# Edge-major sums in the attention stage of a graph kernel

## The chip, the cores and the metric

The kernel runs on one core of one Trainium2 chip. The metric is device time in microseconds of one execution. The operands are fp32 except where bf16 is named.

## What is computed

Two graph layers over 6250 nodes and 206,250 edges, sorted by target node. The first, which the change is about, is an attention (8 heads of 16 features) followed by a feed-forward network; the second is a convolution over the same edges. Cut to the attention:

```python
xl = (x @ W_l + b_l).reshape(-1, H, O)          # H = 8, O = 16
xr = (x @ W_r + b_r).reshape(-1, H, O)
ee = (edge_attr @ W_e).reshape(-1, H, O)        # one row of 128 per edge
m = leaky_relu(xl[src] + xr[dst] + ee, 0.2)
logits = einsum('eho,ho->eh', m, att)
lmax = segment_max(logits, dst)
exl = exp(logits - lmax[dst])
alpha = exl / segment_sum(exl, dst)[dst]
out = segment_sum(xl[src] * alpha[:, :, None], dst) + b_att
```

Then layer norms, GELU network, and the convolution over the edges, none of which the change touches.

## The kernel before

The stages follow one another, each with its own blocks of engine programs: `set_up` (node projections xl and xr in batches of 512 nodes, tables, masks), `attention`, `update_nodes`, `convolution`, `finish_nodes`.

**Set-up.** In its first block TensorE projects xl, VectorE adds b_l (L372) and SyncE stores the table. In the second, TensorE projects xr, and ScalarE and VectorE split it into three bf16 parts (L416, L420, L428, L433), which SyncE stores as `xr_parts` (L383) behind a row of constant loads in the same queue (L380). VectorE then makes masks and limits. GpSimd starts the gathers of the first 8 groups here.

**Attention.** Edges are taken in 403 groups of 512 (4 tiles of 128). The program of each engine is one loop of steps k with software pipelining: `live(n)` is work on group k-n. One step does, per engine:

- GpSimd (L160): four indirect DMAs bring the xl rows of 4 x 128 source nodes into a ring of 24 groups. A slot is free when the message of the group 24 back is made. SyncE loads attributes, windows of xr_parts, relative targets and limits.
- VectorE: the edge one-hot `onehotT` of group k (L698); two accumulations of message sums (L716), whose target block number is read into a register by `value_load` (L703); in some steps parts of the segment maximum; the message of group k-19 (L774, L775); last, the leaky sum of group k-1 (L781).
- TensorE: the logits of group k-3 (L602), the sums of group k-1 (below), the message sums (L634, 8 half-products).
- ScalarE: a fifth of the sums of group k-1 (L668), then a node one-hot for the message group (L672 x 4, L675).

The sums are feature-major: features on partitions, edges along the free side of the bank `pre_ps` (2 slots of 512). W_e is stationary and 512 edge attributes stream past it (L613); the xr windows are stationary and the one-hots stream (L617); the gathered rows are turned by four transposes that accumulate into the same bank (L625). ScalarE takes 0.2 of that with 0.2 b_r as bias, VectorE takes max(sum + b_r, fifth) in one operation (L781), and a matmul with a padded block matrix of att gives the logits with heads on partitions, 12 groups stacked over 96 partitions in one bank (L602).

A block of 12 groups shares the segment maximum: steps 4 to 7 behind a block's last group run four scans of 512 columns (L759, L763, L737, L740) and small operations, exp on ScalarE and transposes back (L648). Messages run 19 groups behind (`STEADY`); in the last steps a rule puts up to two messages in a step. Blocks are of 7, then 12, and at the end 8 and 4 groups.

fp32 matmuls are shown as two instructions each (two half-products).

Of the kernel before, what the change touches and what calls it, by code (L numbers as in the profile page):

```python
# [246 lines left out]
def set_up(nc, sb, q, out, acc, ring):  # L247

    with ExitStack() as ctx:
# [24 lines left out]
        att_col = tile("att_col", [P, 1])  # L274
# [4 lines left out]
        xl_projected, rows_ready, xr_projected = sem("xl_projected"), sem("rows_ready"), sem("xr_projected")  # L279
        high_ready, rest_ready, mid_ready, parts_ready = sem("high_ready"), sem("rest_ready"), sem("mid_ready"), sem("parts_ready")  # L280
# [9 lines left out]
        def in_each(name):  # L290
# [20 lines left out]
        with nc.Block() as block:  # L311
            @block.sync
            def _(sp):
# [13 lines left out]
            def _(pe):  # L327
                pe.wait_ge(weights_loaded, 48)
# [14 lines left out]
            def _(pool):  # L343
                pool.memset(sb["ident"][:, :], 0.0).then_inc(masks, 1)
                pool.memset(sb["att_block"][:, :], 1.0).then_inc(masks, 1)
                pool.iota(p_i[:, :], pattern=[[0, 1]], base=0, channel_multiplier=1).then_inc(masks, 1)
                pool.iota(iota_i[:, :], pattern=[[1, P]], base=0, channel_multiplier=0).then_inc(masks, 1)
                pool.wait_ge(masks, 4)
# [3 lines left out]
                pool.affine_select(out=sb["att_block"][:, :], in_=sb["att_block"][:, :], compare_op=ALU.is_ge, fill=0.0,  # L352
                                   base=0, pattern=[[-O, H]], channel_multiplier=1).then_inc(masks, 1)
                pool.wait_ge(masks, 6)
                pool.affine_select(out=sb["att_block"][:, :], in_=sb["att_block"][:, :], compare_op=ALU.is_ge, fill=0.0,
                                   base=O - 1, pattern=[[O, H]], channel_multiplier=-1).then_inc(masks, 1)

            @block.vector
            def _(dve):
# [5 lines left out]
                dve.wait_ge(masks, 7)  # L365
                dve.tensor_copy(sb["iota"][:, :], iota_i[:, :])
                dve.tensor_copy(sb["row"][:, :], p_i[:, :])
                dve.wait_ge(weights_loaded, 48)
# [5 lines left out]
        with nc.Block() as block:  # L374
# [48 lines left out]
            def _(dve):  # L423
                for n in range(BATCHES + 1):
                    if n < BATCHES:
# [17 lines left out]
                dve.tensor_scalar(sb["b_r"][:, 1:2], sb["b_r"][:, 0:1], 0.2, None, ALU.mult)  # L443
# [27 lines left out]
                dve.tensor_scalar(sb["att_block"][:, :], sb["att_block"][:, :], att_col[:, :], None, ALU.mult)  # L471
# [7 lines left out]
def attention(nc, sb, q, out, acc, ring):  # L479

    with ExitStack() as ctx:
# [6 lines left out]
        def sem(name):  # L488
            return ctx.enter_context(nc.semaphore("attn_" + name))
# [15 lines left out]
        leaky = tile("leaky", [P, 2, GE])  # L505
        att_pad = tile("att_pad", [P, 2 * ROWS - H])
# [20 lines left out]
        pre_ready, fifth_ready, leaky_ready, logit_ready = sem("pre_ready"), sem("fifth_ready"), sem("leaky_ready"), sem("logit_ready")  # L527
        far_ready, exp_ready, factor_ready, msg_ready = sem("far_ready"), sem("exp_ready"), sem("factor_ready"), sem("msg_ready")
# [60 lines left out]
        def _(pe):  # L589
            ident = sb["ident"]  # L590
            pe.wait_ge(zeroed, 6)

            def run(wins):
                def body(k, live):
                    if live(3):
                        g = k.back(3)
                        s, j, n = place(g)
                        pe.wait_ge(leaky_ready, g.uses())
                        if j == 0:
                            at_least(pe, max_steps, s.back(1).index(MS))  # L600
                        lo = (B - 1 - j) * H
                        nc.tensor.matmul(logit_ps[0:n * H, s.slot(2), :], att_pad[:, lo:lo + n * H], leaky[:, g.slot(2), :], start=j == 0, stop=j == n - 1).then_inc(logit_ready, 1)  # L602
# [5 lines left out]
                    if live(1):  # L608
# [6 lines left out]
                        if wins == 1:  # L615
                            rows = NARROW * PARTS
                            nc.tensor.matmul(pre_ps[:, g.slot(2), :], xr_win[0:rows, b, 0, 0, :], onehotT[0:rows, g.slot(2), :], start=False, stop=False)  # L617
                        else:
                            for t in range(TG):
                                cols = slice(t * P, (t + 1) * P)  # L620
                                for c in range(PARTS):
                                    nc.tensor.matmul(pre_ps[:, g.slot(2), cols], xr_win[:, b, t, c, :], onehotT[:, g.slot(2), cols], start=False, stop=False)
                        pe.wait_ge(rows_gathered[g.slot(NX)], g.uses(NX, 16 * TG))
                        for t in range(TG):
                            last = nc.tensor.matmul(pre_ps[:, g.slot(2), t * P:(t + 1) * P], xl_rows[:, g.slot(NX), t, :], ident[:, :],  # L625
                                                    is_transpose=True, start=False, stop=t == TG - 1)
# [855 lines left out]
```

## Time and profile before

| | |
|---|---|
| median of 3 runs | 4461.26 us (4459.04 to 4469.61) |
| the profiled execution, its own time | 4447.07 us |
| its span | 4445.3 us |
| busy: TensorE / its weight loads | 3348.3 us (75%) / 2252.8 us (51%) |
| busy: VectorE | 3110.5 us (70%) |
| busy: ScalarE | 1756.0 us (40%) |
| busy: GpSimd | 3223.2 us (73%) |
| set-up until | about 102 us |
| attention until | about 2133 us |
| node update and convolution | the rest |

A share of busy time is a mean over stages with different limits. Engines named PE, PEld, DVE, ACT, POOL, SP in the rows are TensorE, its weight loads, VectorE, ScalarE, GpSimd and SyncE; a q behind the name is that engine's sequencer or DMA queue. A row "start us, duration us" has the duration of one operation from its start to its end; the next one on the same engine may start a little before that end.

### The profile page before, as it was taken

Reading aid. Unit: us, or ns where it says so; the run is one execution under the profiler, and the core shown is the slowest. Engines: PE = TensorE matmul, PEld = TensorE weight load, DVE = VectorE, ACT = ScalarE, POOL = GpSimd, SP = SyncE. Lnnn points to the kernel's source line nnn. Section 1 sums busy time; section 2 is a strip of 40 time slices with the busy share of each in tenths; the row PEclk is TensorE's granted clock in tenths of the full one; section 3 lists DMA queues with packets and bytes.
Section 4 is the critical chain, followed back from the end, with each engine's and each line's share of the span. In section 5 each row is a group of like instructions: output and inputs, shape, how many; then the busy total and the mean of one; then the engine's idle time right before and its main releaser. Section 6 shows DMA issues by size and latency. Waiting matters only on the chain. (4 is left out here: it accounts for less than half of the span.)

```text
span 4445.3 us, 85281 instructions
## 1 busy us (share of the span) xinstructions
PE 3348.3 (75%) x14932; PEld 2252.8 (51%) x14932; DVE 3110.5 (70%) x9402; ACT 1756.0 (40%) x5040; POOL 3223.2 (73%) x3340
## 2 busy tenths in 40 slices
PE   2877777777777777777768778888778777777876
PEld 2444444444444444444545555555555555555555
DVE  4555555555555556556877888888888888888887
ACT  1455555555555555556423222222222222222222
POOL 3777777777777777775557777777777777777774
PEclk7999999999999999999898999999999999999999
DMA  6645555555545555453111222222222222222221
GB/s 192 180 142 142 143 142 141 142 141 143 142 141 142 141 141 142 143 141 95 62 36 50 56 55 55 56 56 56 55 56 56 56 56 55 56 56 55 56 55 51
DMA packets 395329, 430.88 MB, mean 97 GB/s; under 512 B 195075, under 2 KB 286855, under 8 KB 394904
## 3 DMA queue, kind: packets, MB, share of 16 engines
q1 hardware_dynamic: 291576, 216.71, 17.8%
q0 software_dynamic: 103168, 211.49, 16.8%
q14 instruction: 272, 2.23, 0.2%
q8 instruction: 25, 0.41, 0.0%
q10 hardware_dynamic: 288, 0.04, 0.0%
HBM read 411.11 MB, written 16.78 MB: 96 GB/s over the span
## 5 line engine op out<-in xcount | busy, mean ns | idle before, releaser
L160 POOL DMA_INDIRECT ring_rows<-xl,ring_idx x1612 | 1527.3, 947 | 551.5 <-issue 516.3
L207 POOL DMA_INDIRECT ahead_rows<-feat,ahead_idx x1612 | 1558.2, 967 | 503.9 <-issue 500.2
L1160 PE MATMUL conv_sums_ps<-conv_vals,conv_onehot 128*128 128x256 f32 x3224 | 831.4, 402 | 415.1 <-DVE conv_vals L1254 414.4
L1191 ACT ACTIVATE conv_scaled<-conv_w_ps,c_xT 128x64 f32<-128x64 f32 x1612 | 373.4, 314 | 1431.3 <-PE conv_w_ps L1167 1415.8
L1160 PEld LDWEIGHTS conv_sums_ps<-conv_vals,conv_onehot 128*128 128x128 f32 x3224 | 594.4, 194 | 641.6 <-issue 564.0
L781 DVE SCALAR_TENSOR_TENSOR attn_leaky<-attn_pre_ps,c_b_r,attn_fifth 128x512 f32<-128x512 f32 x403 | 302.1, 750 | 674.9 <-ACT attn_fifth L668 648.5
L668 ACT ACTIVATE attn_fifth<-attn_pre_ps,c_b_r 128x512 f32<-128x512 f32 x403 | 276.8, 687 | 920.8 <-PE attn_pre_ps L625 899.3
L625 PE MATMUL attn_pre_ps<-c_ident,ring_rows 128*128 128x128 f32 x1612 | 265.9, 288 | 485.6 <-DMA ring_rows<-xl,ring_idx 485.1
L625 PEld LDWEIGHTS attn_pre_ps<-c_ident,ring_rows 128*128 128x128 f32 x1612 | 174.8, 142 | 759.6 <-DMA ring_rows<-xl,ring_idx 741.8
L672 ACT ACTIVATE attn_far<-c_iota,c_dst_pos 128x128 f32<-128x128 f32 x1612 | 510.2, 390 | 0.6
L1243 DVE TENSOR_TENSOR conv_dots<-ahead_rows,c_xT 128x384 f32<-128x384 f32 x403 | 225.0, 558 | 362.9 <-DMA ahead_rows<-feat,ahead_idx 362.9
L634 PE MATMUL attn_sums_ps<-attn_msg,attn_onehot 128*128 128x136 f32 x3224 | 460.3, 289 | 12.2 <-DVE c_acc_attn L716 6.6
L613 PE MATMUL attn_pre_ps<-c_xT,c_W_e 128*128 128x512 f32 x806 | 423.3, 607 | 43.9 <-DMA attn_xr_win<-xr_parts 43.9
L1167 PE MATMUL conv_w_ps<-c_Wp,conv_hid 128*128 128x256 f32 x1612 | 431.5, 392 | 0.0
L602 PE MATMUL attn_logit_ps<-attn_leaky,attn_att_pad 128*96 128x512 f32 (+2 forms) x806 | 429.0, 614 | 0.0
L634 PEld LDWEIGHTS attn_sums_ps<-attn_msg,attn_onehot 128*128 128x128 f32 x3224 | 420.2, 198 | 15.2 <-issue 9.3
L1216 DVE TENSOR_SCALAR conv_onehot<-c_iota,c_dst_pos 128x128 f32<-128x128 f32 x1612 | 372.1, 321 | 1.6 <-DVE c_acc_conv L1206 0.8
L1167 PEld LDWEIGHTS conv_w_ps<-c_Wp,conv_hid 128*128 128x128 f32 x1612 | 320.0, 199 | 49.2 <-ACT conv_hid L1197 1.3
L675 ACT ACTIVATE attn_onehot<-attn_far,c_one 128x512 f32<-128x512 f32 x403 | 290.8, 722 | 21.6 <-ACT attn_far L672 5.2
L1177 PE MATMUL conv_hid_ps<-ahead_radial,c_mlp 16*128 16x256 f32 x806 | 281.6, 429 | 22.0 <-PEq L788 22.0
L613 PEld LDWEIGHTS attn_pre_ps<-c_xT,c_W_e 128*128 128x128 f32 x806 | 152.3, 194 | 242.7 <-issue 193.6
L775 DVE TENSOR_TENSOR attn_msg<-ring_rows,attn_turn_ps 128x512 f32<-128x512 f32 x403 | 272.0, 675 | 0.0
(168 smaller groups left out, 4370.1 us busy)
## 6 DMA issues: line engine op xcount, KB each, us to landing
c_xT<-in_attrT SPq DMA_DIRECT2D x403, 256.0 KB
attn_rel<-rel_group SPq DMA_DIRECT2D x403, 126.0 KB
ring_rows<-xl,ring_idx POOLq DMA_INDIRECT x1612
ahead_rows<-feat,ahead_idx POOLq DMA_INDIRECT x1612
ahead_radial<-in_radialT SPq DMA_DIRECT2D x806, 8.0 KB
attn_xr_win<-xr_parts SPq DMA_DIRECT2D x403, 31.5 KB
attn_limit<-limit SPq DMA_DIRECT2D x403, 16.0 KB
ahead_idx<-in_src_tiles SPq DMA_DIRECT2D x403, 2.0 KB
```

Source lines behind the costliest of these rows:

```text
L160: pool.indirect_dma_start(self.rows[:, b, t, :], None, self.q["xl"][:, :], bass.IndirectOffsetOnAxis(ap=self.idx[:, s.slot(2), j * TG + t: ...
L207: pool.indirect_dma_start(self.rows[:, k.slot(U), t, :], None, self.q["feat"][:, :], bass.IndirectOffsetOnAxis(ap=self.idx[b][:, t:t + 1], ...
L602: nc.tensor.matmul(logit_ps[0:n * H, s.slot(2), :], att_pad[:, lo:lo + n * H], leaky[:, g.slot(2), :], start=j == 0, stop=j == n - 1).then ...
L613: nc.tensor.matmul(pre_ps[:, g.slot(2), :], sb["W_e"][:, :], attrT[:, b, :], start=True, stop=False)
L625: last = nc.tensor.matmul(pre_ps[:, g.slot(2), t * P:(t + 1) * P], xl_rows[:, g.slot(NX), t, :], ident[:, :], is_transpose=True, start=Fal ...
L634: last = nc.tensor.matmul(to, onehot[:, g.slot(2), t, :], msg[:, g.slot(2), t, :, :].rearrange("p h o -> p (h o)"), start=wins > 1 or t == ...
L672: nc.scalar.activation(far[:, t, :], sb["iota"][:, :], ACT.Abs, bias=sb["dst_pos"][:, bass.ds(g.index(TG, t), 1)], scale=-1.0).then_inc(fa ...
L781: nc.vector.scalar_tensor_tensor(out=leaky[:, z.slot(2), :], in0=pre_ps[:, z.slot(2), :], scalar=sb["b_r"][:, 0:1], in1=fifth[:, z.slot(2) ...
L1160: last = nc.tensor.matmul(to, onehot[:, g.slot(2), t, :], vals[:, g.slot(2), t, :], start=wins > 1 or t == 0, stop=wins > 1 or t == TG - 1)
L1167: last = nc.tensor.matmul(w_ps[:, g.slot(2), c:TG:2, :], hid2[:, g.slot(2), c * P:(c + 1) * P], sb["Wp"][:, :, :], start=True, stop=True)
L1191: nc.scalar.activation(scaled[:, g.slot(2), t, :], w_ps[:, g.slot(2), t, 0:2 * MUL], ACT.Copy, scale=edge4[:, bass.ds(g.index(TG, t), 1), ...
L1216: last = nc.vector.tensor_scalar(onehot[:, g.slot(2), t, :], sb["iota"][:, :], sb["dst_pos"][:, bass.ds(g.index(TG, t), 1)], None, ALU.is_ ...
```

## The change

The sums are made edge-major: edges on partitions, features along the free side.

- TensorE: the tiles of edge attributes are stationary and W_e streams (4 products of 128 columns); the one-hots are stationary and the xr window streams (4 products). The four transposes of gathered rows and the logit matmul are gone. Once a block, four transposes turn the collected logits into the bank that the scans read.
- VectorE: adds the gathered rows to the bank (last in step k, for group k-1, then `added_ready`); in the next step takes the max with ScalarE's fifth (behind the one-hot), multiplies by att (behind the accumulations), and sums each 16 features into a column of `logits` (behind the message). All four write or read `pre_ps`, of which TensorE gets a slot back only after the sum (`summed_ready`).
- ScalarE: the fifth waits for VectorE's add and has no bias.
- Set-up: b_r is loaded as a row over all partitions in the first block, and VectorE adds it to each batch of xr before the split (ScalarE waits for that); att is loaded as a row over all partitions; the column loads and the block matrix of att are gone.

```diff
@@ set_up
+                sp.dma_start(sb["b_r"][:, :], in_each("L0_gnn_b_r")).then_inc(weights_loaded, 16)
...
-                  (att_col[:, :], q["L0_gnn_att"].rearrange("h o -> (h o)").rearrange("(p a) -> p a", a=1)),
+                  (sb["att"][:, :], q["L0_gnn_att"].rearrange("h o -> (h o)").rearrange("(a n) -> a n", a=1).partition_broadcast(P).rearrange("p a n -> p (a n)")),
...
-                  (sb["b_r"][:, 0:1], q["b_r_column"]),
...
-                        act.wait_ge(xr_projected, n + 1)
+                        act.wait_ge(biased_ready, n + 1)
...
+                def bias(n):
+                    dve.wait_ge(xr_projected, n + 1)
+                    here = proj[:, n % 8, :].rearrange("p (t f) -> p t f", f=D)
+                    nc.vector.tensor_tensor(here, here, bc(sb["b_r"][:, :], 1, NB), ALU.add).then_inc(biased_ready, 1)
+                bias(0)
                 for n in range(BATCHES + 1):
+                    if n + 1 < BATCHES:
+                        bias(n + 1)
@@ attention, tensor
-                    if live(3):
...
-                        nc.tensor.matmul(logit_ps[0:n * H, s.slot(2), :], att_pad[:, lo:lo + n * H], leaky[:, g.slot(2), :], start=j == 0, stop=j == n - 1).then_inc(logit_ready, 1)
+                    if closing(k, 3, live):
+                        s, n, g = closing(k, 3, live)
+                        pe.wait_ge(summed_ready, g.uses())
+                        at_least(pe, max_steps, s.back(1).index(MS))
+                        for t in range(TG):
+                            last = nc.tensor.transpose(logit_ps[0:n * H, s.slot(2), t * P:(t + 1) * P], logits[:, s.slot(2), t, 0:n * H], ident[:, :])
+                        last.then_inc(logit_ready, 1)
...
-                        at_least(pe, leaky_ready, g.back(2).uses())
-                        nc.tensor.matmul(pre_ps[:, g.slot(2), :], sb["W_e"][:, :], attrT[:, b, :], start=True, stop=False)
+                        at_least(pe, summed_ready, g.back(2).uses())
+                        for t in range(TG):
+                            nc.tensor.matmul(pre_ps[:, g.slot(2), t * P:(t + 1) * P], attrT[:, b, t * P:(t + 1) * P], sb["W_e"][:, :], start=t == 0, stop=False)
                         pe.wait_ge(onehotT_ready, g.uses())
...
+                                last = nc.tensor.matmul(pre_ps[:, g.slot(2), cols], onehotT[0:rows, g.slot(2), cols], xr_win[0:rows, b, 0, 0, :], start=False, stop=t == TG - 1)
...
-                        pe.wait_ge(rows_gathered[g.slot(NX)], g.uses(NX, 16 * TG))
-                        for t in range(TG):
-                            last = nc.tensor.matmul(pre_ps[:, g.slot(2), t * P:(t + 1) * P], xl_rows[:, g.slot(NX), t, :], ident[:, :],
-                                                    is_transpose=True, start=False, stop=t == TG - 1)
@@ attention, scalar
-                    act.wait_ge(pre_ready, g.uses())
+                    act.wait_ge(added_ready, g.uses())
...
-                    nc.scalar.activation(fifth[:, g.slot(2), :], pre_ps[:, g.slot(2), :], ACT.Identity, scale=0.2, bias=sb["b_r"][:, 1:2]).then_inc(fifth_ready, 1)
+                    nc.scalar.activation(fifth[:, g.slot(2), :], pre_ps[:, g.slot(2), :], ACT.Copy, scale=0.2).then_inc(fifth_ready, 1)
@@ attention, vector (in the order of the body)
+                    if live(2):                       # behind onehotT
+                        y = k.back(2)
+                        here = pre_ps[:, y.slot(2), :]
+                        dve.wait_ge(fifth_ready, y.uses())
+                        nc.vector.tensor_tensor(here, here, fifth[:, y.slot(2), :], ALU.max).then_inc(leaky_ready, 1)
...
+                    if live(2):                       # behind the accumulations
+                        dve.wait_ge(leaky_ready, y.uses())
+                        nc.vector.tensor_tensor(here, here, bc(sb["att"][:, :], 1, TG), ALU.mult).then_inc(weighed_ready, 1)
...
+                    if live(2):                       # behind the message
+                        dve.wait_ge(weighed_ready, y.uses())
+                        nc.vector.reduce_sum(logits[:, s.slot(2), :, j * H:(j + 1) * H], pre_ps[:, y.slot(2), :].rearrange("p (t h o) -> p t h o", t=TG, o=O),
+                                             mybir.AxisListType.X).then_inc(summed_ready, 1)
                     if live(1):
                         z = k.back(1)
-                        dve.wait_ge(fifth_ready, z.uses())
-                        at_least(dve, logit_ready, z.back(2).uses())
-                        nc.vector.scalar_tensor_tensor(out=leaky[:, z.slot(2), :], in0=pre_ps[:, z.slot(2), :], scalar=sb["b_r"][:, 0:1], in1=fifth[:, z.slot(2), :], op0=ALU.add, op1=ALU.max).then_inc(leaky_ready, 1)
+                        dve.wait_ge(pre_ready, z.uses())
+                        dve.wait_ge(rows_gathered[z.slot(NX)], z.uses(NX, 16 * TG))
+                        nc.vector.tensor_tensor(here, here, xl_rows[:, z.slot(NX), :, :].rearrange("p t f -> p (t f)"), ALU.add).then_inc(added_ready, 1)
```

## Rows read from the trace of the kernel before

**Rows 1.** Busy time by stretch; count in brackets, then TensorE clock, DMA share, GB/s.

```profile
170.00:2030.00 1860.00, 1382.55 (x6657) 818.63 (x6657) 1080.54 (x2663) 977.74 (x2294) 1406.98 (x1487) 0.98 0.50 142
...
2090.00:2133.70 43.70, 26.01 (x127) 22.98 (x125) 28.53 (x76) 25.27 (x65) 0.02 (x1) 0.63 0.01 2
2133.70:4445.00 2311.30, 1802.96 (x7488) 1324.75 (x7488) 1877.37 (x6415) 678.09 (x2525) 1694.44 (x1717) 0.96 0.20 55
```

**Rows 2.** Groups by line, attention stretch 1000 to 1481: busy us, mean ns, idle before.

```profile
L160 POOL DMA_INDIRECT ring_rows<-xl,ring_idx x384 | 363.9, 948 | 117.1 <-issue 116.5 <-DVE attn_msg L775 0.6
...
L634 PE MATMUL attn_sums_ps<-attn_msg,attn_onehot 128*128 128x136 f32 x768 | 108.0, 285 | 0.0
L602 PE MATMUL attn_logit_ps<-attn_leaky,attn_att_pad 128*96 128x512 f32 x192 | 101.9, 613 | 0.0
L613 PE MATMUL attn_pre_ps<-c_xT,c_W_e 128*128 128x512 f32 x193 | 100.9, 605 | 0.0
...
L625 PE MATMUL attn_pre_ps<-c_ident,ring_rows 128*128 128x128 f32 x384 | 63.8, 289 | 122.5 <-DMA ring_rows<-xl,ring_idx 122.4
...
L617 PE MATMUL attn_pre_ps<-attn_onehotT,attn_xr_win 126*128 126x512 bf16 x97 | 37.0, 381 | 0.0
```

**Rows 3.** Waits in the same stretch: us in total, times, longest.

```profile
PEld attn_pre_ps L625 <- DMA ring_rows<-xl,ring_idx: 188.4, 93, 3.7
```

**Rows 4.** Timeline of one step: start us, duration us, engine, line.

```profile
1107.84 0.69 ACT L668 ACTIVATE attn_fifth<-attn_pre_ps,c_b_r 128x512 f32<-128x512 f32 x1 [2.49 <-PE attn_pre_ps L625]
...
1108.56 0.75 DVE L781 SCALAR_TENSOR_TENSOR attn_leaky<-attn_pre_ps,c_b_r,attn_fifth 128x512 f32<-128x512 f32 x1 [2.15 <-ACT attn_fifth L668]
...
1109.22 0.34 DVE L698 TENSOR_SCALAR attn_onehotT<-attn_rel,c_window_row 126x512 bf16<-126x512 bf16 x1
...
1109.68 0.36 DVE L716 SCALAR_TENSOR_TENSOR c_acc_attn<-attn_sums_ps,c_keep,c_acc_attn 128x136 f32 x1
1109.72 0.72 ACT L675 ACTIVATE attn_onehot<-attn_far,c_one 128x512 f32<-128x512 f32 x1
...
1109.96 0.35 DVE L716 SCALAR_TENSOR_TENSOR c_acc_attn<-attn_sums_ps,c_pass_on,c_acc_attn 128x136 f32 x1
1110.22 0.20 DVE L774 COPY attn_msg<-attn_turn_ps 128x32 f32<-128x32 f32 x1
...
1110.32 0.68 DVE L775 TENSOR_TENSOR attn_msg<-ring_rows,attn_turn_ps 128x512 f32<-128x512 f32 x1
```

**Rows 5.** Timeline of a step in which VectorE came to L781 late.

```profile
1149.36 0.74 DVE L781 SCALAR_TENSOR_TENSOR attn_leaky<-attn_pre_ps,c_b_r,attn_fifth 128x512 f32<-128x512 f32 x1
...
1150.28 0.35 DVE L716 SCALAR_TENSOR_TENSOR c_acc_attn<-attn_sums_ps,c_keep,c_acc_attn 128x136 f32 x1
```

**Rows 6.** Line L703, VectorE's sequencer: count, ns min/median/max, first and last start.

```profile
L703 DVEq TENSOR_LOAD <-c_tile_block x96: 302/306/314, 1003.8 to 1479.0; - x96
```

**Rows 7.** Timeline, set-up: 512-element VectorE operations on PSUM, end to end.

```profile
38.78 0.69 DVE L428 TENSOR_TENSOR set_proj<-set_proj,set_parts 128x512 f32<-128x512 f32 x1
...
39.38 0.68 DVE L433 TENSOR_TENSOR set_parts<-set_proj,set_parts 128x512 bf16<-128x512 f32 x1
```

**Rows 8.** Timeline, set-up: the longest reduction of the kernel before.

```profile
85.62 0.55 DVE L452 TENSOR_REDUCE set_widest<-set_span 1x1 f32<-1x403 f32 x1
```

**Rows 9.** Groups by line, set-up stretch 20 to 29.

```profile
L334 PE MATMUL set_proj<-c_W_l,c_xT 128*128 128x128 f32 x78 | 8.9, 275 | 0.0
```

**Rows 10.** Groups by line, attention's last stretch 2110 to 2128.

```profile
L634 PE MATMUL attn_sums_ps<-attn_msg,attn_onehot 128*128 128x136 f32 x56 | 11.9, 392 | 6.9 <-DVE c_acc_attn L716 4.9 <-ACT attn_onehot L675 2.0
```

**Rows 11.** Timeline, set-up: DMA issues of the SyncE queue.

```profile
44.37 3.13 SPq L380 DMA_DIRECT2D c_b_r<-in_b_r_column  x1
...
48.03 27.27 SPq L383 DMA_DIRECT2D xr_parts<-set_parts  x13
```

**Rows 12.** Timeline, attention's start: first gather, first matmul pair.

```profile
102.79 0.94 POOL L160 DMA_INDIRECT ring_rows<-xl,ring_idx  x1 [28.75 <-POOLq L374]
...
108.06 2.07 PE L613 MATMUL attn_pre_ps<-c_xT,c_W_e 128*128 128x512 f32 x2 [43.90 <-DMA attn_xr_win<-xr_parts]
```

More of the change, by code:

```diff
@@ L327, in _ @@
             def _(pe):
[L328 removed]
+                pe.wait_ge(weights_loaded, 64)
                 for n in range(BATCHES):
@@ L611, in body @@
                         pe.wait_ge(attr_xr_loaded[b], g.uses(ND, 16 * (1 + wins)))
-                        at_least(pe, leaky_ready, g.back(2).uses())
-                        nc.tensor.matmul(pre_ps[:, g.slot(2), :], sb["W_e"][:, :], attrT[:, b, :], start=True, stop=False)
+                        at_least(pe, summed_ready, g.back(2).uses())
+                        for t in range(TG):
+                            nc.tensor.matmul(pre_ps[:, g.slot(2), t * P:(t + 1) * P], attrT[:, b, t * P:(t + 1) * P], sb["W_e"][:, :], start=t == 0, stop=False)
                         pe.wait_ge(onehotT_ready, g.uses())
[L615 to L618, printed above, removed]
-                            for t in range(TG):
-                                cols = slice(t * P, (t + 1) * P)
-                                for c in range(PARTS):
-                                    nc.tensor.matmul(pre_ps[:, g.slot(2), cols], xr_win[:, b, t, c, :], onehotT[:, g.slot(2), cols], start=False, stop=False)
-                        pe.wait_ge(rows_gathered[g.slot(NX)], g.uses(NX, 16 * TG))
-                        for t in range(TG):
-                            last = nc.tensor.matmul(pre_ps[:, g.slot(2), t * P:(t + 1) * P], xl_rows[:, g.slot(NX), t, :], ident[:, :],
-                                                    is_transpose=True, start=False, stop=t == TG - 1)
+                        for t in range(TG):
+                            cols = slice(t * P, (t + 1) * P)
+                            if wins == 1:
+                                rows = NARROW * PARTS
+                                last = nc.tensor.matmul(pre_ps[:, g.slot(2), cols], onehotT[0:rows, g.slot(2), cols], xr_win[0:rows, b, 0, 0, :], start=False, stop=t == TG - 1)
+                            else:
+                                for c in range(PARTS):
+                                    last = nc.tensor.matmul(pre_ps[:, g.slot(2), cols], onehotT[:, g.slot(2), cols], xr_win[:, b, t, c, :], start=False, stop=t == TG - 1 and c == PARTS - 1)
                         last.then_inc(pre_ready, 1)
@@ L717, in body @@
                                                                op0=ALU.mult, op1=ALU.add).then_inc(acc_steps, 1)
+                    if live(2):
+                        y = k.back(2)
+                        here = pre_ps[:, y.slot(2), :].rearrange("p (t f) -> p t f", f=D)
+                        dve.wait_ge(leaky_ready, y.uses())
+                        nc.vector.tensor_tensor(here, here, bc(sb["att"][:, :], 1, TG), ALU.mult).then_inc(weighed_ready, 1)
                     if closing(k, 7, live):
@@ L776, in body @@
                                                 bc(weights, 3, O), ALU.mult).then_inc(msg_ready, 1)
+                    if live(2):
+                        y = k.back(2)
+                        s, j, _ = place(y)
+                        if j == 0:
+                            at_least(dve, logit_ready, s.back(2).uses())
+                        dve.wait_ge(weighed_ready, y.uses())
+                        nc.vector.reduce_sum(logits[:, s.slot(2), :, j * H:(j + 1) * H], pre_ps[:, y.slot(2), :].rearrange("p (t h o) -> p t h o", t=TG, o=O),
+                                             mybir.AxisListType.X).then_inc(summed_ready, 1)
                     if live(1):
                         z = k.back(1)
[L779 to L781 removed]
+                        here = pre_ps[:, z.slot(2), :]
+                        dve.wait_ge(pre_ready, z.uses())
+                        dve.wait_ge(rows_gathered[z.slot(NX)], z.uses(NX, 16 * TG))
+                        nc.vector.tensor_tensor(here, here, xl_rows[:, z.slot(NX), :, :].rearrange("p t f -> p (t f)"), ALU.add).then_inc(added_ready, 1)
                 steps(dve, G, PEEL, U, TAIL, body, sum(LAST))
@@ L1452 @@
     arrays = {k: np.ascontiguousarray(v) for k, v in a.items()
-              if k.startswith("L0") and k[len("L0_gnn_"):] not in NODE_ROWS + ("b1", "b_r")}
+              if k.startswith("L0") and k[len("L0_gnn_"):] not in NODE_ROWS + ("b1",)}
     arrays |= {
```

40 lines of the change are left out of this document (11 added, 29 removed).

## Prediction

> **What bounds the kernel now.** I read the profile's page first for the stages and each engine's share, then the busy times by stretch, then groups, waits and the timeline of one attention step. The change touches set-up and attention; from 2133.7 us on (2,311 us of the span) nothing of it is left [rows 1].
>
> Attention goes through 403 groups of 512 edges, and each step gathers four tiles of rows on GpSimd. In the steady stretch 170 to 2030 GpSimd starts 1,487 gathers in 1,860 us: 1.25 us each, 5.00 us a step [rows 1]. One gather is 0.948 us long, and the idle time before the next is put down to issue alone, 116.5 of 117.1 us [rows 2]: GpSimd waits for nobody. TensorE waits for the gathered rows instead, 188 us in 481 on its weight loads [rows 3]. So attention runs at 5.00 us a step by the gather queue. The other engines have room: TensorE is busy 1,382.6 of 1,860 us, VectorE 1,080.5, which is 2.91 us a step [rows 1]. A change that only unloads TensorE buys nothing in this stretch. What counts is whether VectorE, which gets the work, stays under 5.00.
>
> **TensorE, part by part.** Removed: the logit matmul, 101.9 us over 96 steps or 1.06 us a step, and the four transposes of L625, 0.66 us [rows 2]. Kept in amount, with the operands' roles exchanged: W_e, now four products of 128 columns. The same shape in set-up takes 8.9 us for 78 half-products, 0.114 each [rows 9], so 8 of them are 0.91 us, against 1.05 now (100.9 over 96) [rows 2]. The one-hots become four products; they cost between today's 0.38 in all and four times that if each paid what one long one does [rows 2]; I take 0.5, since in L334 the loads of weights are covered too. The message sums stay at 1.12 us (108.0 over 96) [rows 2]. That makes 2.5 us a step, plus four transposes once in 12 steps. At half clock it is about 5, still off the path (see the rivals).
>
> **VectorE, part by part.** Removed: L781. Added each step: the add of gathered rows, the max, the product with att, the sum over 16, all over 512 elements with an operand in PSUM. The nearest rows for the first three are L428 and L433, 0.69 and 0.68 us long, but the second starts 0.60 after the first [rows 7]. So one costs the engine 0.60 when work follows and 0.69 when somebody waits for its end. The reduction has no row of its size. The longest is 0.55 for 403 elements [rows 8]; below, that is its price; above, scaled in full to 512, it is 0.70. I take 0.69 long and 0.60 to the next start, as the tensor operations.
>
> The order in the code is what costs more than the busy time. The add of group k-1 ends step k. ScalarE's scaled copy then needs it, and the max at the head of step k+1 needs ScalarE. Only the edge one-hot, 0.34 us [rows 4], lies between. Counted from the add's start:
> - add 0.69, hand-over 0.03 (ScalarE's 1107.84 + 0.69 to VectorE's 1108.56), ScalarE 0.69, hand-over 0.03 [rows 4]: the max starts at 1.45 (rounded up). The engine is idle about 0.5 of it.
> - Behind the max, L703 reads a block number into a register before L716 can be issued, and the sequencer reaches it only once the max has been released. Today L716 starts 1.12 us after an L781 that had waited (1108.56 to 1109.68) [rows 4], but 0.92 after one that came late and found its input there (1149.36 to 1150.28) [rows 5]. The first figure is thus the register's path, not the engine's; the load alone is 0.306 us [rows 6]. L698's issue, today in between, falls away, so a bit less than 1.12. I take 1.00; bounds 0.60 (hidden wholly, the engine's own pace) and 1.12.
> - L716 twice, 0.28 and 0.26; the product 0.60; L774 0.10 [rows 4]; L775 0.60; the reduction 0.60; then the next add.
> Sum: 1.45 + 1.00 + 0.54 + 0.60 + 0.10 + 0.60 + 0.60 = 4.89 us.
>
> To this come the block-end scans and small operations, which don't change. Today a step without them keeps VectorE occupied from 1108.56 to 1111.00 less a hole of 0.12, 2.32 us [rows 4]; the mean is 2.91 [rows 1]; the difference, 0.59, with short waits, is 0.62 a step. Total 5.51 us against the gathers' 5.00. VectorE becomes the bound, and the gathers then wait for it: a ring slot comes free with its message, 24 groups on, while messages lag 19, so they stay five groups ahead, and their latency is covered.
>
> The Trainium skill, "VectorE: DVE Perf Modes", section "The DRAIN you can't avoid", says that the next operation doesn't start until the one before has emptied the pipe. Rows 7 show it starting 0.09 us before the end, so here the rule doesn't hold for such pairs. By the rule each operation would cost its whole length, and the step would be about 0.5 us longer.
>
> **Beginning and end.** Where no messages are made (the first 19 steps), a step is 1.45 + 0.73 (the product waits for the max's end) + 0.73 + 0.60 = 3.5 us. VectorE starts about 3 us after the first matmul pair at 108.06 [rows 12], so it reaches step 19 at 111 + 19 x 3.5 + 7 (scans of the first block, 12 x 0.6) = 185. The gathers have that group by 102.8 + 12 x 5.0 + 2 = 165, which is when it is worked on today. So 18 to 20 us are lost before the steady part; I take 18. From there 384 steps at +0.51 are 195 us. In the last 12 steps the rule for messages puts 17 instead of 12: five more at 0.10 + 0.60 + 0.54 and part of a register read, 7 us. What follows the last group (43.7 us from 2090 on) [rows 1] has no new work and stays.
>
> **Set-up.** The column load of b_r holds the SyncE queue 3.13 us, and the stores of xr_parts are queued behind it [rows 11]; it goes, which can gain up to 3.1. The bias adds are 13 x 0.60 = 7.8 us on VectorE, hidden while it waits for those stores and lost if they aren't. The row of b_r must land before the first matmul, under 1 us. Between -3 and +6; I take -1.
>
> **Sum.** 18 + 195 + 7 - 1 = +219 us. Against the profiled execution, span 4445.3 and own time 4447.1, that gives 4,664 and 4,666. The median of the three runs is 14 us above that execution; a median afterwards should be 4461.3 + 219 = 4,680. Its own range: a step of 5.36 to 5.70 (the register path 0.15 shorter, or two operations 0.1 dearer) is 4,620 to 4,755.
>
> **Rivals.**
> - L703 is hidden behind the max (the register path costs nothing beyond 0.60). For it: 0.92 in the fed case [rows 5]. Against it: the max is always a waiting instruction in the new order. Step 5.11, 384 x 0.11 = 42, with the ends 66: about 4,525. Chance 0.12, a third of it for something half-way, near 4,600.
> - The operations are dearer than 0.60: a reduction in groups of 16 above 0.70, products written back into PSUM that must empty, further waits between four dependent operations. Each 0.1 us a step is 38 us. Six operations at full length add 0.5, 200 us: 4,880. (The Trainium skill's section on the DRAIN, named above, would have it so.) Against it, rows 7 are just such an operation, in place in PSUM. Chance 0.15, of it 0.03 for the whole 0.5, mostly 4,755 to 4,850.
> - TensorE falls to 1.2 GHz and joins the chain. In attention it is now granted 0.98 of 2.4 GHz at 74% busy; in the tail, with gaps, 0.63 [rows 1]. After the change it is busy 2.5 of 5.5 us. At the low level the message sums are 11.9 x 8/56 = 1.70 us even in that mixed tail [rows 10], the whole 4.8 to 5.3. Its sums must wait for ScalarE's one-hot (the scaled copy at 0.72 to 1.41 of the count above, then 1.9 more [rows 4]), but VectorE needs them only a step later. So the clock may well fall; that this costs time takes more than 5.5 us of TensorE work. Then 5.9 a step: 4,830. Chance 0.05.
> - Not slower. Both waits on VectorE vanish: if ScalarE's 0.69 were covered and L703 too, the step would be 0.60 x 5 + 0.54 + 0.10 + 0.27 (one-hot) + 0.62 = 4.53, under 5.00, and the gather queue would still set the pace: about 4,461. It decides at a step of 5.00, so 0.51 us of the 0.9 us of waits must be wrong. The data dependency add, ScalarE, max leaves no room that I see. Chance 0.05, of it 0.01 for a gain from set-up.
> The forecast keeps 0.63.
>
> **From cases to numbers.** A change under 0.3% (13 us) can't be told from none here. Slower by more: 0.94; within: 0.05; faster: 0.01. The range 4,560 to 4,800 holds the forecast (0.63), the half-way case (0.04), two thirds of the dearer one (0.10) and a cheap case of the clock (0.02): 0.79.
>
> **What would show it.** In the steady stretch: steps of 5.5 us; VectorE's busy share from 58% to about 84%; GpSimd idle for L775's release, not issue; TensorE no longer waiting for gathered rows; ScalarE's L668 released by VectorE's add; the max idle about 0.5 us for ScalarE, and L716 about 0.3 to 0.4 for issue. A max that starts at once after the one-hot breaks the first step; an L716 0.60 after the max breaks the second; a reduction of 1 us breaks the price; gathers still bound by issue break the whole.

## The result

The changed kernel takes 4703.39 us (median of 8 runs, 4699.09 to 4705.69) against 4465.87 for the kernel before in the same comparison (8 runs, 4459.04 to 4469.61): ratio 1.0532, 95% interval 1.0521 to 1.0544. It is 237.5 us slower; forecast were 4,680 and +219.

The profiled execution has a span of 4704.9 us. Busy time of the changed kernel in its steady stretch (columns as in [rows 1]: TensorE, its weight loads, VectorE, ScalarE, GpSimd, each with its count, then TensorE clock, DMA share, GB/s):

```profile
170.00:2030.00 1860.00, 1279.01 (x7133) 1136.42 (x7131) 1567.87 (x3410) 848.72 (x2062) 1275.53 (x1346) 0.71 0.46 129
```

The steady stretch of 1,860 us now holds 1,346 gathers instead of 1,487 [rows 1], so a step is 5.53 us instead of 5.00. VectorE is busy 84% of it, TensorE 69%, at a granted clock of 0.71 of 2.4 GHz instead of 0.98, so partly at its low level.

Its groups in the stretch 1000 to 1481, the ones that answer to [rows 2] (86 steps here, 96 before; busy us, mean ns, idle before):

```profile
L160 POOL DMA_INDIRECT ring_rows<-xl,ring_idx x345 | 327.1, 948 | 154.8 <-issue 94.2 <-DVE attn_msg L777 60.6
L629 PE MATMUL attn_sums_ps<-attn_msg,attn_onehot 128*128 128x136 f32 x688 | 149.4, 381 | 91.2 <-ACT attn_onehot L670 78.3 <-DVE c_acc_attn L713 12.5
L612 PE MATMUL attn_pre_ps<-c_W_e,c_xT 128*128 128x128 f32 x690 | 142.5, 372 | 48.6 <-DVE attn_logits L785 48.5
```

And its waits there (us in total, times, longest), to be set beside [rows 3]:

```profile
ACT attn_fifth L663 <- DVE attn_pre_ps L792: 250.1, 87, 5.2
...
POOL ring_rows L160 <- DVE attn_msg L777: 60.6, 38, 3.1
...
DVE attn_pre_ps L695 <- ACT attn_fifth L663: 33.7, 82, 0.5
DVE c_acc_attn L713 <- issue: 26.7, 75, 0.7
```

TensorE's wait for gathered rows is gone. GpSimd, which waited for nobody, now waits 60.6 us for VectorE's message; the other 94.2 us of its idle time are still issue, the short gap ahead of most gathers. VectorE waits for ScalarE in 82 of 86 steps and for issue ahead of L713 in 75.

One step on the timeline, to be read against [rows 4]. It goes from one add (L792) to the next; a second step up to its own next add follows:

```profile
1105.22 0.69 DVE L792 TENSOR_TENSOR attn_pre_ps<-attn_pre_ps,ring_rows 128x512 f32<-128x512 f32 x1
...
1105.45 1.13 PE L612 MATMUL attn_pre_ps<-c_W_e,c_xT 128*128 128x128 f32 x8 [0.40 <-DVE attn_logits L785]
...
1105.82 0.34 DVE L690 TENSOR_SCALAR attn_onehotT<-attn_rel,c_window_row 126x512 bf16<-126x512 bf16 x1
...
1105.94 0.60 ACT L663 ACTIVATE attn_fifth<-attn_pre_ps 128x512 f32<-128x512 f32 x1 [2.32 <-DVE attn_pre_ps L792]
...
1106.58 0.70 DVE L695 TENSOR_TENSOR attn_pre_ps<-attn_pre_ps,attn_fifth 128x512 f32<-128x512 f32 x1 [0.42 <-ACT attn_fifth L663]
...
1107.62 0.36 DVE L713 SCALAR_TENSOR_TENSOR c_acc_attn<-attn_sums_ps,c_keep,c_acc_attn 128x136 f32 x1 [0.35 <-issue]
...
1107.90 0.35 DVE L713 SCALAR_TENSOR_TENSOR c_acc_attn<-attn_sums_ps,c_pass_on,c_acc_attn 128x136 f32 x1
1108.17 0.69 DVE L720 TENSOR_TENSOR attn_pre_ps<-attn_pre_ps,c_att 128x512 f32<-128x512 f32 x1
...
1108.77 0.20 DVE L776 COPY attn_msg<-attn_turn_ps 128x32 f32<-128x32 f32 x1
...
1108.86 0.68 DVE L777 TENSOR_TENSOR attn_msg<-ring_rows,attn_turn_ps 128x512 f32<-128x512 f32 x1
...
1109.46 0.68 DVE L785 TENSOR_REDUCE attn_logits<-attn_pre_ps 128x32 f32<-128x512 f32 x1
...
1110.06 0.69 DVE L792 TENSOR_TENSOR attn_pre_ps<-attn_pre_ps,ring_rows 128x512 f32<-128x512 f32 x1
...
1110.29 2.05 PE L612 MATMUL attn_pre_ps<-c_W_e,c_xT 128*128 128x128 f32 x8 [0.37 <-DVE attn_logits L785]
...
1111.41 0.70 DVE L695 TENSOR_TENSOR attn_pre_ps<-attn_pre_ps,attn_fifth 128x512 f32<-128x512 f32 x1 [0.41 <-ACT attn_fifth L663]
...
1114.89 0.69 DVE L792 TENSOR_TENSOR attn_pre_ps<-attn_pre_ps,ring_rows 128x512 f32<-128x512 f32 x1
```

Add to add is 4.84 us. The max (L695) starts 0.42 us after the one-hot (L690) is done, 0.04 after ScalarE's copy; L713 starts 1.04 after the max; from there on operation follows operation at about 0.60, 0.27 or 0.10 without a gap.

### The profile page after: what moved, and what is told of

Its sections match the earlier page's. It is cut to its first block and busy times, and to the rows that moved or that the text cites. A ratio compares the mean times of both kernels' runs of the same rounds, so it can differ in the third digit from the quotient of the medians.

```text
span 4704.9 us, 89154 instructions
## 1 busy us (share of the span) xinstructions
PE 3408.1 (72%) x16281; PEld 2748.8 (58%) x16281; DVE 3827.9 (81%) x10620; ACT 1722.8 (37%) x5040; POOL 3232.8 (69%) x3337
## 5 line engine op out<-in xcount | busy, mean ns | idle before, releaser
L1171 PE MATMUL conv_sums_ps<-conv_vals,conv_onehot 128*128 128x256 f32 x3224 | 842.2, 406 | 408.8 <-DVE conv_vals L1265 407.4
L629 PE MATMUL attn_sums_ps<-attn_msg,attn_onehot 128*128 128x136 f32 x3224 | 686.7, 377 | 422.8 <-ACT attn_onehot L670 347.3
L629 PEld LDWEIGHTS attn_sums_ps<-attn_msg,attn_onehot 128*128 128x128 f32 x3224 | 585.4, 264 | 501.0 <-DVE c_acc_attn L713 429.2
L612 PE MATMUL attn_pre_ps<-c_W_e,c_xT 128*128 128x128 f32 x3224 | 672.7, 375 | 278.5 <-DVE attn_logits L785 231.8
L612 PEld LDWEIGHTS attn_pre_ps<-c_W_e,c_xT 128*128 128x128 f32 x3224 | 597.4, 277 | 327.3 <-issue 241.0
L663 ACT ACTIVATE attn_fifth<-attn_pre_ps 128x512 f32<-128x512 f32 x403 | 240.9, 598 | 1200.2 <-DVE attn_pre_ps L792 1200.2
L695 DVE TENSOR_TENSOR attn_pre_ps<-attn_pre_ps,attn_fifth 128x512 f32<-128x512 f32 x403 | 281.9, 699 | 158.2 <-ACT attn_fifth L663 157.1
L720 DVE TENSOR_TENSOR attn_pre_ps<-attn_pre_ps,c_att 128x512 f32<-128x512 f32 x403 | 278.4, 691 | 0.8
L792 DVE TENSOR_TENSOR attn_pre_ps<-attn_pre_ps,ring_rows 128x512 f32<-128x512 f32 x403 | 276.9, 687 | 0.6 <-PE attn_pre_ps L618 0.6
L785 DVE TENSOR_REDUCE attn_logits<-attn_pre_ps 128x32 f32<-128x512 f32 x403 | 274.6, 681 | 0.4
```

The source lines that it names most:

```text
L612: nc.tensor.matmul(pre_ps[:, g.slot(2), t * P:(t + 1) * P], attrT[:, b, t * P:(t + 1) * P], sb["W_e"][:, :], start=t == 0, stop=False)
L629: last = nc.tensor.matmul(to, onehot[:, g.slot(2), t, :], msg[:, g.slot(2), t, :, :].rearrange("p h o -> p (h o)"), start=wins > 1 or t == ...
L695: nc.vector.tensor_tensor(here, here, fifth[:, y.slot(2), :], ALU.max).then_inc(leaky_ready, 1)
L1171: last = nc.tensor.matmul(to, onehot[:, g.slot(2), t, :], vals[:, g.slot(2), t, :], start=wins > 1 or t == 0, stop=wins > 1 or t == TG - 1)
```

## The experiments

Each comparison is with the kernel before on the same chip. On the chips of the experiments that kernel took about 4439 us, not 4466, so ratios are what to compare; absolute times differ by 0.6%. In the traces part of that lies behind attention: the untouched stages take 2302.6 to 2307.0 us in the eight experiments, 2311.6 in the kernel before and 2325.2 in the changed one (start of the next stage to the end of the span). Where two times are close, the start of the next stage in the traces says more about attention.

**1. The add moved ahead of message and reduction.** No work is removed.

```diff
@@ attention, vector
+                    if live(1):   # the add with its two waits, as it stood at the end of the body
...
+                        nc.vector.tensor_tensor(here, here, xl_rows[...], ALU.add).then_inc(added_ready, 1)
                     for g in messages(k, 0, live):
...
                     if live(2):   # reduce_sum
...
-                    if live(1):
...
-                        nc.vector.tensor_tensor(here, here, xl_rows[...], ALU.add).then_inc(added_ready, 1)
```

> The changed kernel, with VectorE's add of gathered rows moved ahead of the message and the sum over 16, so that ScalarE's 0.60 us copy runs under those two (1.2 us). No work is removed. Theory (VectorE's order of waits makes the step of 5.55 us): the wait for ScalarE, 0.41 a step, goes, and since the max then no longer waits, the register read of L700 gets its lead too, 0.35. The step would be 4.8, under the gathers' 5.00, so the gather queue sets the pace again: 4703 minus 384 x 0.55 = 4490, between 4470 and 4530. Rival (the amount of VectorE's work, or TensorE at the low clock, makes the step): nothing is removed, so 4680 to 4710.

Measured: 4457.76 us against 4439.60, ratio 1.0038 (1.0024 to 1.0053). The rival would have stayed at 1.053. By ratio this is 4483 on the first scale; the theory's 4490 (4470 to 4530) is met. The steady stretch:

```profile
170.00:2030.00 1860.00, 1236.40 (x7949) 1111.34 (x7950) 1700.67 (x3804) 946.81 (x2299) 1401.40 (x1481) 0.82 0.53 143
```

Two waits of the stretch 1000 to 1481, and one of the whole steady stretch:

```profile
POOL ring_rows L160 <- issue: 114.3, 375, 0.3
DVE attn_pre_ps L774 <- DMA ring_rows<-xl,ring_idx: 20.8, 24, 2.8
```

```profile
DVE c_acc_attn L713 <- issue: 0.3, 2, 0.2
```

1,481 gathers, a step of 5.02: the gather queue sets the pace again, GpSimd's idle time is issue, and VectorE's add waits for gathered rows in a quarter of the steps. This one move takes both waits away: the one for ScalarE is gone from the list, and the one ahead of L713 is down to 2 steps. VectorE is busier (91%) than in the changed kernel (84%) while the kernel is by ratio some 220 us faster. TensorE's clock is 0.82.

**2. Only the register read moved ahead of the max.**

```diff
@@ attention, vector
+                    blocks = [[dve.value_load(sb["tile_block"][...]) for w in range(wins)] for n in messages(k, 2 if wins == 1 else 1, live)]
                     if live(2):   # the max
...
                     for n in messages(k, 2 if wins == 1 else 1, live):
-                        block_of = [dve.value_load(sb["tile_block"][...]) for w in range(wins)]
+                        block_of = blocks.pop(0)
```

> The changed kernel, with only the register read of the block number issued ahead of the max instead of behind it. Theory: L713 starts 0.60 us after the max instead of 1.04, 0.44 us a step; the wait for ScalarE stays. Step 5.11, 4703 - 384 x 0.44 = 4535, between 4515 and 4560. Rival (the 0.35 us of idle time before L713 is only where slack shows, another chain is as long): 4680 to 4710.

Measured: 4537.55 against 4439.60, ratio 1.0221 (1.0204 to 1.0238). By ratio that is 4565 on the first scale, 139 us less than the changed kernel, not 169, and just outside the theory's 4515 to 4560. In the traces the next stage starts 145 us earlier (2234.47 against 2379.70). The direction is the theory's; the size is four fifths to six sevenths. Its timeline, add to add:

```profile
1099.86 0.69 DVE L794 TENSOR_TENSOR attn_pre_ps<-attn_pre_ps,ring_rows 128x512 f32<-128x512 f32 x1
...
1101.22 0.70 DVE L697 TENSOR_TENSOR attn_pre_ps<-attn_pre_ps,attn_fifth 128x512 f32<-128x512 f32 x1 [0.42 <-ACT attn_fifth L663]
1101.83 0.35 DVE L715 SCALAR_TENSOR_TENSOR c_acc_attn<-attn_sums_ps,c_keep,c_acc_attn 128x136 f32 x1
...
1104.25 0.69 DVE L794 TENSOR_TENSOR attn_pre_ps<-attn_pre_ps,ring_rows 128x512 f32<-128x512 f32 x1
```

L715 (L713 of the changed kernel) starts 0.61 after the max, and the step of this kind is 4.39 instead of 4.84: the full 0.45. The mean between groups 19 and 390 went from 5.54 to 5.14, 0.40: in the changed kernel the wait for the register was there in 75 of 86 steps (third fence of the result), and 0.44 x 75/86 is 0.38. I had counted it in every step. The wait for ScalarE is unchanged, 0.42 in the row.

**3. Both moves.** The two edits above together.

> Both moves together. Theory: VectorE's step is about 4.7 with the turn of the loop in it, under 5.00 with more room, so the same as with the add moved alone, at most 15 us faster: 4475 to 4500. If the register read still held VectorE up with the add moved alone, this one is clearly faster than that one.

Measured: 4461.91 against 4439.60, ratio 1.0052 (1.0035 to 1.0069). Same as the first within the intervals. The time alone can't show that the register read is free once the max no longer waits for ScalarE, since the gather queue sets the pace in both; the row of L713 in the first experiment does.

**4. The kernel before with less TensorE work.** The logit matmul of groups 2 to 12 of a block streams 32 columns instead of 512; most logits are left out.

```diff
@@ attention, tensor (kernel before)
+                        cols = slice(0, GE if j == 0 else 32)
-                        nc.tensor.matmul(logit_ps[0:n * H, s.slot(2), :], att_pad[:, lo:lo + n * H], leaky[:, g.slot(2), :], ...)
+                        nc.tensor.matmul(logit_ps[0:n * H, s.slot(2), cols], att_pad[:, lo:lo + n * H], leaky[:, g.slot(2), cols], ...)
```

> The kernel before, in which the logit matmul of a block's groups 2 to 12 streams 32 columns instead of 512 (most logits are left out): about 0.9 of 1.06 us of TensorE work a step less. Theory (attention is bound by the gather queue): no change, within 0.3% of the kernel before, about 4466. Rival (TensorE, 74% busy, was the bound or part of it): 403 x 0.9 = 360 us faster, or a good part of that.

Measured: 4440.56 against 4439.60, ratio 1.0001 (0.9992 to 1.0011).

```profile
170.00:2030.00 1860.00, 1323.79 (x6667) 918.25 (x6666) 1083.83 (x2667) 978.93 (x2299) 1406.98 (x1487) 0.88 0.52 142
```

The same 1,487 gathers as in [rows 1], to the last one. TensorE was not the bound; taking work off it was worth nothing in this stage.

**5. More VectorE work where VectorE waits.** A second one-hot operation into a spare tile (its declaration is left out here), in every step.

```diff
@@ attention, vector
+                        nc.vector.tensor_scalar(spare[0:rows, k.slot(4), :], rel[0:rows, k.slot(ND), :], row[0:rows, :], None, ALU.is_equal)
                         nc.vector.tensor_scalar(onehotT[0:rows, k.slot(2), :], rel[0:rows, k.slot(ND), :], row[0:rows, :], None, ALU.is_equal).then_inc(onehotT_ready, 1)
```

> The changed kernel with a second one-hot operation (0.27 us to the next start) on VectorE beside L690, into a spare tile, in every step: it lies where VectorE now waits 0.41 us for ScalarE. Theory (the step is made by the chain add, ScalarE, max): no change, ratio to the kernel before 1.050 to 1.056 as for the changed kernel. Rival (the amount of VectorE's work makes the step): 403 x 0.27 = 109 us more, ratio 1.077.

Measured: 4687.26 against 4438.55, ratio 1.0559 (1.0543 to 1.0575). The rival's 1.077 is excluded; the value is 0.0027, or 12 us, above the changed kernel's, with intervals that touch. The added work is 109 us. In the trace these 12 us don't lie in attention: the next stage starts at 2379.32, against 2379.70 in the changed kernel.

```profile
1100.93 0.69 DVE L794 TENSOR_TENSOR attn_pre_ps<-attn_pre_ps,ring_rows 128x512 f32<-128x512 f32 x1
1101.53 0.35 DVE L691 TENSOR_SCALAR attn_spare<-attn_rel,c_window_row 126x512 bf16<-126x512 bf16 x1
1101.79 0.35 DVE L692 TENSOR_SCALAR attn_onehotT<-attn_rel,c_window_row 126x512 bf16<-126x512 bf16 x1
1102.29 0.70 DVE L697 TENSOR_TENSOR attn_pre_ps<-attn_pre_ps,attn_fifth 128x512 f32<-128x512 f32 x1
...
1105.77 0.69 DVE L794 TENSOR_TENSOR attn_pre_ps<-attn_pre_ps,ring_rows 128x512 f32<-128x512 f32 x1
...
2379.32 0.52 DVE L1031 TENSOR_SCALAR c_W_convA<-c_W_convA 128x128 f32<-128x128 f32 x1 [3.01 <-PEq L480]
```

Two one-hot operations lie between add and max, and add to add is still 4.84.

**6 and 7. Gathers earlier.** The kernel before, and the changed kernel with the add moved early, each with 13 groups gathered in set-up.

```diff
-EARLY = 8
+EARLY = 13
```

> The kernel before, with the gathers of 13 groups instead of 8 issued in set-up's second block (EARLY = 13), where GpSimd otherwise sits idle 28.75 us until attention starts. Theory (attention is bound by the gather queue from its first to its last group): 5 x 5.0 = 25 us less, ratio 0.994 (0.993 to 0.996). Rival (set-up's stores share the DMA engines and end later by as much, or the end is set elsewhere): 0.998 to 1.002.

> The changed kernel with the add moved early, and the gathers of 13 groups issued in set-up. In that kernel VectorE was about 24 us behind the kernel before after 30 steps and caught up with the gather queue after about 100, ending 11 us behind. Theory: the gather queue has the lead of 25 us, but VectorE bounds the first steps and GpSimd can be only 5 groups ahead of it, so part of the lead is lost: ratio 0.997 to 1.003, against 1.004 without. Rival (the head costs nothing): 0.998 as the full 25 us, or 1.004 if all is lost.

Measured: the kernel before 4431.05 against 4438.55, ratio 0.9981 (0.9972 to 0.9990); the other 4465.80, ratio 1.0060 (1.0046 to 1.0074). Neither theory is met. Of the 25 us a third came, which is at the edge of the rival's 0.998 to 1.002; for the kernel whose first steps VectorE bounds nothing came, and 1.0060 lies above every case that was named. The first of the two is the fastest version of this study, by 0.2%. Its trace shows where the gain went. Nine gathers beside VectorE's set-up work took up to twice their time (last section), set-up's last gather starts at 103.77, and attention begins later; GpSimd then had to wait for the third load of indices, which SyncE issues only inside attention. Attention's first gather, and GpSimd's own wait in 90 to 400:

```profile
109.91 0.94 POOL L160 DMA_INDIRECT ring_rows<-xl,ring_idx  x1 [5.19 <-POOLq L374]
```

```profile
POOL ring_rows L160 <- DMA ring_idx<-in_src_tiles: 9.0, 1, 9.0
```

Against 102.79 in [rows 12] the first is 7.1 us. With the 9.0 that is about what is missing: 17 us by the medians, 14 in the traces, where the next stage starts at 2122.38 instead of 2133.69.

**8. Longer loops.** The changed kernel with 48 steps in a turn of attention's loops.

```diff
@@ attention
-        U = SPAN
-        NX = U
+        U = 2 * SPAN
+        NX = SPAN
@@ place (lines_in_slot is scaled likewise)
-    return Step(s, g.i, SPAN // B), j, SIZES[s]
+    return Step(s, g.i, g.stride // B), j, SIZES[s]
```

> The changed kernel with attention's loops holding 48 steps a turn instead of 24 (7 turns instead of 15, same work). In the changed kernel VectorE sits idle for issue 2.4 to 3.4 us ahead of L690 once a turn. Theory (it is a cost per turn, and it lies on VectorE's path now): 8 x 2.7 = 22 us less, ratio 1.048. Rival (a cost of the amount of code, or hidden): 1.053.

Measured: 4656.40 against 4438.55, ratio 1.0488 (1.0474 to 1.0503): 0.0044 or 20 us less than the changed kernel. VectorE's idle time ahead of its first operation of a turn, of the changed kernel (170 to 2250; three of its pauses are put down to TensorE's sums) and of this one (170 to 2200):

```profile
DVE attn_onehotT L690 <- issue: 30.4, 11, 3.4
DVE attn_onehotT L690 <- PE attn_pre_ps L618: 8.5, 3, 3.2
```

```profile
DVE attn_onehotT L690 <- issue: 15.8, 6, 3.2
```

Six pauses instead of 14, 15.8 us instead of 38.9, each 2.6 to 2.8 us: the pause goes with the turn and does not grow with the 48 steps. Behind a pause the max finds ScalarE's copy done and does not wait its 0.41 us, so eight pauses fewer are worth about 20 us. Attention gained more: the next stage starts at 2350.19 instead of 2379.70, 29.5 us earlier, and against experiment 5's kernel, which ran beside this one and is as long in attention as the changed kernel, the median is 31 us less. The other ten microseconds were not taken apart.

## Why the prediction was right, step by step

**What bounded the kernel before.** Right. The fourth experiment takes work off TensorE and moves nothing, and the first returns to 1,481 of the 1,487 gathers.

**VectorE becomes the bound, by order more than by amount.** Right. Step without block-end work, forecast 4.89, measured 4.84: ScalarE's copy is 0.60 long, not 0.69 (it is a Copy without a bias now, not an Identity with one; no run takes the two apart), so the max starts 1.36 after the add instead of 1.45; the register path is 1.04, not 1.00; the reduction is 0.68 long and 0.60 to the next start, as assumed. Experiment 2 takes the wait for the register away alone, 1 takes both away, and 5 fills the one for ScalarE with work that costs attention nothing. The idle times ahead of the operations, 0.41 and 0.35, are the "0.5" and "0.3 to 0.4" of the text. One sign was met in part only: GpSimd was to be idle for the message "not issue", and 94.2 of its 154.8 us are issue.

**The rule of the DRAIN.** Rows 7 decided it and were right: add, max, product, message and reduction each last 0.68 to 0.70 and follow one another at 0.60. The prediction gave only half of the section that it names. The Trainium skill, "VectorE: DVE Perf Modes", section "The DRAIN you can't avoid", adds that a next operation that is not held starts earlier. That half agrees with these rows.

**TensorE's clock.** The clock did fall, to 0.71, with gaps in every step where TensorE waits for VectorE or ScalarE, and cost next to nothing in the steady part (VectorE waits for TensorE 11 us in 170 to 2250). The timeline above shows it: the W_e products take 1.13 us in one step and 2.05 in the next, and the steps around them are 4.84 (1105.22 to 1110.06) and 4.83 us (1110.06 to 1114.89). TensorE was busy 3.8 us a step (1279 us over 336 steps), not 2.5: the 2.5 was summed at the high level, and its 0.91 for the W_e products is 1.13 in the shorter step shown. Whether the clock cost something in the last 12 steps (below), where I had put it at nothing, is open.

**The sum, term by term.** The one-hot of group 19 (the 20th step), that of group 402 and the first operation of the next stage, in the kernel before:

```profile
161.37 0.35 DVE L698 TENSOR_SCALAR attn_onehotT<-attn_rel,c_window_row 126x512 bf16<-126x512 bf16 x1
...
2078.09 0.34 DVE L698 TENSOR_SCALAR attn_onehotT<-attn_rel,c_window_row 126x512 bf16<-126x512 bf16 x1
...
2133.69 0.52 DVE L1018 TENSOR_SCALAR c_W_convA<-c_W_convA 128x128 f32<-128x128 f32 x1 [2.72 <-PEq L481]
```

that of group 390 there:

```profile
2016.20 0.34 DVE L698 TENSOR_SCALAR attn_onehotT<-attn_rel,c_window_row 126x512 bf16<-126x512 bf16 x1
```

and of groups 19, 390 and 402 and the next stage in the changed kernel:

```profile
178.70 0.34 DVE L690 TENSOR_SCALAR attn_onehotT<-attn_rel,c_window_row 126x512 bf16<-126x512 bf16 x1
...
2232.44 0.39 DVE L690 TENSOR_SCALAR attn_onehotT<-attn_rel,c_window_row 126x512 bf16<-126x512 bf16 x1
...
2316.11 0.34 DVE L690 TENSOR_SCALAR attn_onehotT<-attn_rel,c_window_row 126x512 bf16<-126x512 bf16 x1
...
2379.70 0.52 DVE L1029 TENSOR_SCALAR c_W_convA<-c_W_convA 128x128 f32<-128x128 f32 x1 [2.79 <-PEq L480]
```

- Start and head: 178.70 - 161.37 = +17.3; forecast 18 - 1 = 17. The closeness is in part luck: the two times behind it were forecast as 185 and 165, 6 and 4 us too late. In it set-up is +2.4 at the first one-hot (109.35 against 106.99) where I said -1; but the fourth experiment's kernel, whose set-up is that of before, begins at 109.14, so these two microseconds can't be told from scatter between executions.
- Groups 19 to 390: 2053.74 instead of 1854.83 for 371 steps, +198.9 or 0.536 a step; forecast 0.51 a step, 189. The missing part is the turn of the loop, a term that was not in the sum at all:

```profile
1174.41 0.35 DVE L690 TENSOR_SCALAR attn_onehotT<-attn_rel,c_window_row 126x512 bf16<-126x512 bf16 x1 [2.96 <-issue]
```

  2.96 us of idle time for issue, once in 24 steps; the 14 pauses of experiment 8's first fence are 38.9 us in all, 0.10 a step. In the kernel before VectorE stood still there too (3.8 to 4.6 us ahead of L698), while rows were being gathered. That the mean is only 0.026 above the forecast is luck: the rest of the step was forecast about 0.08 too long, 0.05 of it in the step shown above.
- The last 12 steps: 83.7 instead of 61.9 us, +21.8; forecast 12 x 0.51 + 7 = 13. Mis-sized: with two messages a step, VectorE waits for TensorE's sums, whose granted clock is 0.67 there (2232 to 2316) against 1.00 in the last 12 steps of the kernel before, and which wait for ScalarE's node one-hots in part (VectorE's wait in 2240 to 2335 of the changed kernel):

```profile
DVE attn_msg L776 <- PE attn_sums_ps L629: 15.4, 11, 2.7
```

- What follows the last group: 63.6 instead of 55.6, +8.0; forecast 0. "No new work" was wrong: the last groups still go through the new VectorE operations there. VectorE is busy 6.0 us more, at about the same clock of TensorE and with about the same waits for it (9.4 us, 9.8 before). The kernel before and the changed one:

```profile
2078.00:2133.70 55.70, 36.22 (x186) 29.69 (x184) 39.43 (x105) 35.81 (x91) 2.47 (x4) 0.71 0.02 6
```

```profile
2316.00:2379.70 63.70, 39.02 (x194) 34.64 (x193) 45.41 (x114) 38.70 (x98) 0.02 (x1) 0.68 0.00 1
```

- Together the next stage starts 246.0 us later; forecast 219. So the forecast was 27 us short up to there. That it is only 18.5 short in the medians, which moved 237.5, is luck: the untouched stages took 13.6 us longer in the profiled execution after than in the one before, and that one lay 19 us under its median of 4465.87, the one after 3 us above its own.

Of the rivals, the hidden register read came true only where the read was moved ahead. The forecast's own range of 4,620 to 4,755 and the wider one hold the time. The chances as listed add up to 0.95 for slower and 0.04 for within, not 0.94 and 0.05; nothing here hangs on it.

What stays open: how the 9 us beyond the forecast in the last 12 steps divide between clock and message work, and what the ten microseconds of experiment 8 are that its pauses don't explain. A version of the edge-major form that beats the kernel before was not found: with the add moved early it is 0.4% (18 us) slower, 11 us of it in the trace up to the last group's one-hot (2090.68 against 2079.68 in the kernel of experiment 4).

## What to carry to other kernels

Before moving work from a busy engine, ask what sets the stage's pace: here a gather queue at 5.00 us a step, so that 1 us less on TensorE was worth nothing and VectorE had 2.1 us to give. When an in-order engine takes part in a chain with another one, count the step from the start of the operation that the other engine needs to the one that needs it back, and put independent work of at least that length between; here 1.3 us of work (message and reduction) stood on the wrong side of the add, and moving the add gave back some 220 us by ratio (229 in the traces up to the next stage, 2151.01 against 2379.70) without removing an instruction. A register read behind a waiting instruction is such a chain too, and a pause at each turn of a loop starts to count when its engine becomes the bound.

## What the runs showed of the hardware that was not expected

**Gathers beside VectorE work in SBUF.** In the kernel of experiment 6, GpSimd gathers during VectorE's integer work in set-up:

```profile
75.43 0.94 POOL L160 DMA_INDIRECT ring_rows<-xl,ring_idx  x1 [0.30 <-issue]
75.65 1.88 DVE L436 TENSOR_TENSOR set_rel_lines<-set_lines,set_group_base 124x1664 bf16<-124x1664 int32 x1
...
76.68 1.67 POOL L160 DMA_INDIRECT ring_rows<-xl,ring_idx  x1 [0.30 <-issue]
77.45 1.89 DVE L437 TENSOR_TENSOR set_rel_lines<-set_lines 124x1664 bf16<-124x1664 int32 x1
...
78.65 1.50 POOL L160 DMA_INDIRECT ring_rows<-xl,ring_idx  x1 [0.30 <-issue]
```

A gather is 0.94 us alone, and 1.67 and 1.50 beside operations of L436 and L437; the one that had started 0.22 us before L436 kept its 0.94, and the seven that follow take 1.24 to 1.86. In attention, where VectorE's large operations have an operand in PSUM, the mean stays at 0.947 to 0.948 with VectorE 84 to 91% busy. The Trainium skill, "SBUF — State Buffer", section "Who interferes with whom", says that a VectorE instruction with two SBUF inputs contends with a GpSimd instruction that reads SBUF, and that whichever is issued first holds the shared ports for its whole length while the other is blocked. L436 and L437 have both inputs in SBUF, a gather's indices (`ring_idx`) lie there too, and the lengths fit that, though no run took the operations apart.

**TensorE's clock.** In the steady stretch the granted clock was 0.98 before [rows 1], 0.88 in experiment 4, 0.82 in experiment 1 and 0.71 in the changed kernel, each a mean of the two levels. The pace was the same within half a per cent in the first three: where TensorE is not the bound, the lower clock cost no more than that.
